# Input statistics two batches in front, later weight loads, and a selection search by two bits a round, in an eight-batch AdaLN kernel

### What does this kernel compute?

```python
xhat = (x - mean(x)) * rsqrt(var(x) + 1e-5)          # per token
h    = xhat * (1 + scale[batch]) + shift[batch]      # scale, shift from a small product with c
s    = einsum('bnd,d->bn', h, tok)                    # two tokens: 16 rows of 1024 scores
b, a, cur = -s, 0, 4.0
for _ in range(20):                                   # soft scores
    sb = (s + b) / cur
    a  = cur * (log(288) - logsumexp(sb))
    b  = -relu(s + a)
    cur = max(cur * 0.7, 0.03)
scores = exp((s + a + b) / cur)
sel_scores, sel_idx = top_k(scores, 256)              # exactly, per row
w_used = alpha * sign(w), alpha = mean|w| per row     # for the weights w1, w2 of the second block
```

### Which lines change?

Four edits, all in the setup and the selection:

- **Weights.** w1 and w2 leave ACT's queue and are issued by SP inside its loop over the batches, behind the stores of batches 1 and 2; wqk too, behind batch 2; the modulation weights behind batch 0. The eleven loads that only the main loop needs are issued by SP in the selection block. The way of the scale and shift rows through `mod_d` is put in front of x of batch 3, the second half of the rows is read behind batch 1.
- **Statistics two ahead.** In its loop over u, DVE does `offset(u+1)`, `statistics(u+2)`, both `take_turned`, `variance(u+2)`, `modulate(u)`. POOL does `power(u+2)`, `shift(u)`. ACT normalizes batch u+1, half by half, between the two `take_turned` of batch u. The columns and rows of the modulation move from batches 1 to 5 to batches 3 to 7, the signs to batches 3 to 7.
- **Soft scores.** The step no longer waits for `cm` before `cu`; the subtraction of `cm` goes into the bias of ACT's exponential.
- **Search.** Two bits a round: three counts (one in the last round), one PE product of 128x4, a maximum over the candidates kept; 16 rounds, each with two pieces of `other` work.

```diff
                 offset(0)
+                statistics(1)
+                variance(1)
                 for u in range(B):
                     if u + 1 < B:
-                        statistics(u + 1)
+                        offset(u + 1)
+                    if u + 2 < B:
+                        statistics(u + 2)
                     take_turned(2 * u)
-                    if u + 1 < B:
-                        variance(u + 1)
                     take_turned(2 * u + 1)
+                    if u + 2 < B:
+                        variance(u + 2)
                     modulate(u)
-                    if u + 1 < B:
-                        offset(u + 1)
...
                 for u in range(B):
-                    normalize(u)
-                    if u == 0:
-                        s.wait_ge(v_set, mark["md0"])
-                    take_turned(2 * u)
-                    take_turned(2 * u + 1)
+                    for h in range(2):
+                        if u + 1 < B:
+                            normalize(u + 1, h)
+                        take_turned(2 * u + h)
                     if u:
                         take_scores(u - 1)
...
+                    if u == 3:
+                        s.wait_ge(in_w1, 16)
+                    if u == 6:
+                        s.wait_ge(in_w2, 16)
...
-                    if u == 1:
+                    if u == 3:
                         t.wait_ge(in_mod, 32)
...
                 power(0)
+                power(1)
                 for u in range(B):
-                    if u + 1 < B:
-                        power(u + 1)
+                    if u + 2 < B:
+                        power(u + 2)
                     shift(u)
...
                 for it in range(1, NITER):
                     settle()
-                    step(v.tensor_scalar(cm, smax, na, None, ALU.min))
+                    step(v.tensor_scalar(cm, smax, na, -1.0 / temper[it], ALU.min, ALU.mult))
+                    give_act(v.tensor_scalar(cu, cs, na, None, ALU.min))
                     settle()
-                    give_act(v.tensor_scalar(cu, cs, na, cm, ALU.min, ALU.subtract))
-                    step(v.tensor_scalar(cmt, cm, -temper[it] * LOG_K, None, ALU.add))
+                    step(v.tensor_scalar(cmt, cm, LOG_K, None, ALU.add))
...
-                for bit in range(30, -1, -1):
+                for shift in list(range(29, 0, -2)) + [0]:
+                    nk = 4 if shift else 2
                     settle()
-                    step(v.tensor_scalar(candi, thri, 1 << bit, None, ALU.bitwise_or))
+                    step(v.scalar_tensor_tensor(out=candi[:, 0:nk], in0=digit[:, 0:nk], scalar=shift, in1=thri.broadcast_to([P, nk]),
+                                                op0=ALU.logical_shift_left, op1=ALU.bitwise_or))
                     settle()
-                    give_pe(v.tensor_scalar(m1, cw, cand, None, ALU.is_lt, ALU.add, accum_out=cnt))
+                    for k in range(1, nk):
+                        ins = v.tensor_scalar(m3[k - 1], cw, cand[:, k:k + 1], None, ALU.is_lt, ALU.add, accum_out=cnt4[:, k:k + 1])
+                    give_pe(ins)
+                    next(other, None)
                     next(other, None)
                     take_pe()
-                    step(v.tensor_scalar(acci, bank[4][:, 0:1], float(NQ), None, ALU.is_lt))
+                    step(v.scalar_tensor_tensor(out=sel4[:, 0:nk], in0=bank[4][:, 0:nk], scalar=float(NQ), in1=cand[:, 0:nk],
+                                                op0=ALU.is_lt, op1=ALU.mult))
                     settle()
-                    step(v.scalar_tensor_tensor(out=thri, in0=acci, scalar=bit, in1=thri,
-                                                op0=ALU.logical_shift_left, op1=ALU.bitwise_or))
+                    step(v.tensor_reduce(thr, sel4[:, 0:nk], AX_X, ALU.max))
```

More of the change, by code:

```diff
@@ L504, in _, with normalize @@
                 s.activation(sg, cT, ACT.Exp, scale=-1.0).then_inc(a_sig, 1)
-                for dst, name in ((w1r, "w1"), (w2r, "w2")):
-                    s.dma_start(dst, a[name].rearrange("(k p) m -> p k m", p=P)).then_inc(in_mlp, 16)
-                def normalize(u):
+                def normalize(u, h):
                     _, _, rs, nb = r_small(u)
                     s.wait_ge(r_nb, u + 1)
-                    for i in range(T):
+                    for i in range(TH * h, TH * (h + 1)):
                         x = xs[u % XB][:, i]
                         ins = s.activation(x, x, ACT.Identity, scale=rs[:, i:i + 1], bias=nb[:, i:i + 1])
-                        if i % TH == TH - 1:
-                            ins.then_inc(r_xhat, 1)
+                    ins.then_inc(r_xhat, 1)
                 def take_turned(H):
@@ L612, in _ @@
                         rows_of(1)
-                    elif 2 <= u < 6:
-                        t.wait_ge(a_rows, u - 1)
-                        rows_of(u)
+                    elif 4 <= u < 8:
+                        t.wait_ge(a_rows, u - 3)
+                        rows_of(u - 2)
             @block.gpsimd
@@ L694, in adaln_kernel @@
         pmax, smax, na, cm, cmt, part, lns, cnt, ndef, flag = (col(i) for i in range(10))
-        thr, cand, acc = (col(16 + i) for i in range(3))
-        thri, candi, acci = thr.bitcast(I32), cand.bitcast(I32), acc.bitcast(I32)
+        thr, cand, cnt4, sel4, digit = (small[:, o:o + n] for o, n in ((16, 1), (20, 4), (24, 4), (28, 4), (32, 4)))
+        thri, candi, digit = (w.bitcast(I32) for w in (thr, cand, digit))
+        m3 = (m1, m2, posm)
         row, row8 = at(arena, 2048, [P])[0:1, :], at(arena, 2176, [2 * B])[0:1, :]
@@ L762, in _ @@
                 sp.dma_start(xn[:, :, :], h_d[0:N, :].rearrange("(t p) d -> p t d", p=P)).then_inc(in_h, 16)
+                for dst, name in ((wqkv, "wqkv"), (wlo, "wlo"), (whq, "whq"), (whk, "whk"), (whv, "whv"), (who, "who"),
+                                  (win, "win"), (wv1, "wv1"), (wo1, "wo1")):
+                    sp.dma_start(dst[:, :, :], a[name].rearrange("(k p) m -> p k m", p=P)).then_inc(in_rest, 16)
+                sp.dma_start(wfo[:, :], a["wfo"]).then_inc(in_rest, 16)
+                sp.dma_start(nullk[:, :], a["nullk"]).then_inc(in_rest, 16)
                 sp.wait_ge(v_mods, 20)
@@ L878, in _ @@
                     take_act()
-                    step(v.tensor_scalar(na, lns, temper[it], cmt, ALU.mult, ALU.add))
+                    step(v.tensor_scalar(na, lns, cmt, temper[it], ALU.subtract, ALU.mult))
                 settle()
@@ L999, in _ @@
                     s.wait_ge(c_to_act, it)
-                    s.activation(cex, cu, ACT.Exp, scale=1.0 / temper[it], accum_out=part).then_inc(sum_ready, 1)
+                    s.activation(cex, cu, ACT.Exp, scale=1.0 / temper[it], bias=cm, accum_out=part).then_inc(sum_ready, 1)
                     s.wait_ge(sum_all, it)
@@ L1036, in _ @@
                 take_vec()
-                for bit in range(31):
+                for nk in 15 * (4,) + (2,):
                     take_vec()
-                    t.matmul(bank[4][:, 0:1], group, cnt, start=True, stop=True).then_inc(c_pe, 1)
+                    t.matmul(bank[4][:, 0:nk], group, cnt4[:, 0:nk], start=True, stop=True).then_inc(c_pe, 1)
                 take_vec()
```

57 lines of the change are left out of this document (34 added, 23 removed).

### What does the profiler show before the change?

One profiled execution on the slowest core, in us unless ns is written; L12 is line 12 of the kernel. 1 busy time (PEld: TensorE's weight loads), 2 busy tenths in 40 slices (PEclk: granted clock), 3 DMA queues, 4 the chain that ended last, 5 costly groups with the idle time before them and its releaser, 6 DMA issues. The chain is left out here.

```text
span 4531.3 us, 59820 instructions
## 1 busy us (share of the span) xinstructions
PE 3707.8 (82%) x19271; PEld 2088.0 (46%) x19271; DVE 2506.3 (55%) x6742; ACT 1969.1 (43%) x4531; POOL 1486.8 (33%) x1807
## 2 busy tenths in 40 slices
PE   5368568997799877997789877998789877998787
PEld 2235334465345544465344644465344644455433
DVE  5664556446472665536573575636664464726652
ACT  4223343554355442544445442644435543544433
POOL 3223342234422442224422443234412344224411
PEclk8579779998899988998899988999889978999889
DMA  7110122002300023001300013001220023000220
GB/s 247 39 32 13 43 48 55 18 11 50 90 13 23 18 44 79 15 21 43 88 21 14 20 41 90 13 23 41 65 46 14 11 50 90 13 23 18 46 56 5
DMA packets 207650, 191.30 MB, mean 42 GB/s; under 512 B 12993, under 2 KB 189377, under 8 KB 207306
## 3 DMA queue, kind: packets, MB, share of 16 engines
q1 hardware_dynamic: 198466, 170.33, 15.1%
q0 software_dynamic: 3328, 8.39, 0.7%
q10 hardware_dynamic: 5552, 8.75, 0.5%
HBM read 121.73 MB, written 65.11 MB: 41 GB/s over the span
## 5 line engine op out<-in xcount | busy, mean ns | idle before, releaser
L2295 ACT ACTIVATE arena<-pb 128x512 f32<-128x512 f32 (+3 forms) x1536 | 672.4, 491 | 346.3 <-PE pb L1527 340.0
L2380 POOL TENSOR_TENSOR arena<-arena,small 128x512 f32<-128x512 f32 x256 | 284.9, 1115 | 487.5 <-DVE small L1705 486.9
L2124 ACT ACTIVATE arena<-arena,small 128x256 f32<-128x256 f32 x512 | 256.0, 500 | 428.3 <-DVE small L1688 423.8
L2544 POOL TENSOR_SCALAR_AFFINE_SELECT arena<-arena 128x256 f32<-128x256 f32 x512 | 219.4, 431 | 623.2 <-ACT arena L2295 620.7
L1979 DVE TENSOR_REDUCE arena<-pb 128x1 f32<-128x512 f32 x512 | 333.6, 682 | 119.0 <-PE pb L1502 117.1
L1544 PE MATMUL pb<-arena,v 128*17 128x512 f32 (+3 forms) x3072 | 373.5, 513 | 25.9 <-POOL arena L2544 17.9
L1527 PE MATMUL pb<-arena 98*128 98x512 bf16 (+3 forms) x1152 | 351.6, 343 | 15.5 <-ACT arena L2295 10.5
L1688 DVE CUSTOM_DVE_ANT_0 arena<-pb,wmask 128x256 f32<-128x256 f32 x512 | 196.1, 420 | 248.7 <-PE pb L1244 237.5
L1971 DVE TENSOR_REDUCE arena<-pb 128x4 f32<-128x512 f32 x256 | 173.0, 688 | 229.0 <-PE pb L1493 195.0
L1244 PE MATMUL pb<-arena 128*128 128x256 f32 x1024 | 284.5, 403 | 6.3 <-issue 4.9
L1622 PE MATMUL pb<-xh,w1T 128*128 128x512 f32 x512 | 264.4, 658 | 8.6 <-DVE xh L1845 8.6
(11 more groups left out here) (354 smaller groups left out, 7698.2 us busy)
## 6 DMA issues: line engine op xcount, KB each, us to landing
split_q<-arena SPq DMA_DIRECT2D x384, 64.0 KB
arena<-split_q SPq DMA_DIRECT2D x64, 384.0 KB, 4.4
split_k<-arena SPq DMA_DIRECT2D x192, 64.0 KB
arena<-split_k SPq DMA_DIRECT2D x24, 384.0 KB, 14.5
xn<-h_d SPq DMA_DIRECT2D x8, 1024.0 KB
xt<-in_x SPq DMA_DIRECT2D x16, 512.0 KB, 3.9
heavy_d<-arena SPq DMA_DIRECT2D x8, 1024.0 KB, 13.3
xn<-heavy_d SPq DMA_DIRECT2D x8, 1024.0 KB, 5.5
```

Source lines behind the costliest of these rows:

```text
L2124: ins = s.activation(pm[n % 3][:, j], sm[n % 2][:, j], ACT.Exp, bias=nmx[:, 2 * sl + j:2 * sl + j + 1], scale=-1.0, accum_out=sml[:, 2 * s ...
L2295: s.activation(pp[pn % 4][:, h % 2, 0:w_], bank[n % 3][:, 0:w_], ACT.Exp).then_inc(a_exp1, 1)
L2380: g.tensor_tensor(pm[n % 3], pm[n % 3], rcl[:, 2 * sl:2 * sl + 2].unsqueeze(2).broadcast_to([P, 2, 2 * P]), ALU.mult).then_inc(p_norm0, 1)
L2544: g.affine_select(out=p2, in_=p2, pattern=[[0, 2], [1, P]], compare_op=ALU.is_ge, fill=0.0, base=0, channel_multiplier=-1).then_inc(p_tri, 1)
```

### How fast was the old version?

| | us |
|---|---|
| median of 3 runs | 4534.14 (4528.21 to 4534.41) |
| the profiled execution | 4533.02 |
| its span | 4531.3 |
| setup | 0 to about 135 |
| selection | about 135 to 275 |
| main loop | from about 275 |
| busy, of the span | PE 82%, DVE 55%, ACT 43%, POOL 33% |

### What happened to the run time?

The edit hardly moved the run time (-0.31%).

The changed kernel takes 4511.4 us (median of 16 runs, 4503.8 to 4522.5), the kernel before 4525.4 (16 runs beside them, 4518.2 to 4534.4): ratio 0.9969, 95% interval 0.9960 to 0.9979, so 14.0 us less (9.5 to 18). The profiled execution took 4512.3 us, its span is 4510.5. The forecast was 4521 (4508 to 4532), worked out against a profiled execution of 4533.0 that, as the larger sample shows, lay 7.6 us above its kernel's median.

The account below looks back on a forecast made before the run. It took the setup as bound by a DMA hole, then by nearly equal DVE, ACT and PE, and the selection by one dependent chain. Search -13.1, soft scores -2.2, setup +3.0 make -12.3 on 4533.0: 4521 us (4508 to 4532).

Parts of the forecast that it names:

- M0: Setup: DVE's first modulation, forecast at 27.7 us, 24 us earlier than 51.66.
- The port lock: Setup: power waits for DVE's modulation (3.7 us), offset for POOL's shift (4.5 us), so modulations come 13.4 us apart.
- Rival 1: Setup: power or offset isn't held, their tiles being small; last modulation at 103.9, total 4500 us; chance 0.12.
- Batch 3: Setup: PE's columns (6.14 us) and the rows behind them add 6 us to this batch's period.
- bursts at the lower level: Setup: 1.3 us added for PE's bursts of work that begin at the lower clock level.
- The search: Selection: two bits a round, rounds of 2.15 us, sum 36.8 us, a gain of 13.1 us (11 to 14.5).
- Long pairs: Search: the three normalization pairs of other work (about 1.45 us each) exceed DVE's free time by 0.7, 2.1 us together.
- tight pairs: Search: 0.5 us added to its sum for tight pairs of other work.
- The soft scores: Selection: cu no longer waits for cm and has one operand less, 0.16 us a step; gain 2.2 us (1 to 3.6).
- The loads: Setup and selection: later weight loads cost nothing; at 8 us periods w1 and x of batch 6 come within some us of need.
- Rival 2: Search: each round waits for both pieces of other work, 2.85 us; gain 4.3, total 4530 us; chance 0.04.
- Rival 3: Main loop: same instructions, but an earlier start may fall otherwise; four more long batches give 4545 us; chance 0.04.

Follow-up runs that it names:

- Experiments 1 to 3: Three one-change kernels on the changed kernel: var_early, offset_columns, and one with GpSimd's shift put ahead of its power (4515.9 us, one run).
- var_early: Changed kernel with DVE's variance(u+2) moved between the two take_turned of batch u; 4495.6 us, ratio 0.9925 to the kernel before.
- casts_late: var_early with the casts of identb and cmask (and the copy of modc) behind the offset instead of ahead of it; 4499.4 us, one run.
- setup_only: Kernel before with only the change's setup and weight loads, search and soft scores as before; 4530.2 us, ratio 1.0004.
- spread: signs_late with PE's columns split over batches 3, 4, 5 and all rows moved between turn and dots; 4489.2 us, ratio 0.9912 to the kernel before.
- loads_early: casts_late with loads of modulation weights, w1, w2 and wqk1 issued at the start behind x of batch 4; 4501.0 us, ratio 0.9935 to the kernel before.
- signs_late: var_early with both casts where DVE waits for batch 1's power, and signs of w1 one batch later; 4493.9 us, ratio 0.9914 to the kernel before.
- offset_columns: Changed kernel with the 128x8 offset written as eight 128x1 operations with one tensor input each; 4502.5 us, one run.
- no_bias: Changed kernel whose soft-score exponential has no bias operand and a constant scale, sums not the reference's; 4513.2 us, one run.

### Why was the prediction right, and where it wasn't?

- **M0** was put at 27.7 and came at 27.86, in part by luck. x of batch 0 came at 12.12, not 11.5, and the stretch behind `offset(1)` (statistics, two copies, variance) made up for it: it took 4.8 us (23.06 to 27.86), not 5.2.
- **The port lock**, the step on which the forecast stood against 4500, held: powers 3.62 (3.7), offsets 4.47 (4.5), from batch 2 to 7, periods of 13.0 (13.4). Experiments 1 to 3 show it by its order, its form and its place in the chain. One of the rows given for it, the one at 968.77, is of an operation with one tensor input: it shows that such a one is held too, and nothing of the two-input form. Rival 1, the offset that gets through, fell; its price was near: it put the last modulation at 103.9. var_early, where of the offsets only that of batch 2 is held, has it at 106.87, and casts_late, where only the cast of `cmask` is held, as the rival has it, at 103.90. That this is the rival's figure to the tenth is partly luck, since ACT waited for w1 there.
- **Batch 3** was mis-sized, in the term "PE's columns and the rows behind them add 6 to the period": they added 10.0, since the columns took 8.11 us for 6.14 and the dots 6.19 for 3.59, at granted clocks of 0.66 and 0.57. The three periods ahead of it were 0.4 us shorter each than forecast, which took back 1.2. The 1.3 us that I had added for bursts at the lower level were too few, and so the setup ended 4.9 us later, not 3. In the other trace of this setup with all else as before (setup_only) it ended level with the kernel before (135.41). The honest term would have been a range of 0 to 5 us from the clock alone; the bounds given, -5 to +8, held it.
- **The search** brought 14.3, not 13.1. Long pairs cost 0.53 us each, not 0.7, and tight pairs nothing in place of 0.5.
- **The soft scores** brought 1.3, not 2.2: the step that failed is one that isn't there. I counted `cu` with one operand less, and not that the operand goes to ACT's exponential, 0.09 us a step. Without it the gain would have been 3.2 us, above my value.
- **The loads** cost nothing, as said, but for 2.11 us at w1; that they would come within some us of their need at periods of 8 us was borne out by var_early, casts_late and spread.
- **Rival 2** (rounds of 2.85) fell. **Rival 3** (a longer main loop) did not come about, but what it rests on is real: the same main loop lasts anything from 4242 to 4262 us.
- **The total.** -10.7 us in the head, -12.3 forecast; the errors of the terms, +1.9, -1.2 and +0.9, partly cancel. In the two profiled executions the kernels lie 20.7 us apart, of which 10.0 are in the main loop, which the change doesn't touch. The medians are 14.0 apart, with an interval that holds 10.7. What the remaining 3.3 us are, if they are anything, stays open.

### What carries over to other kernels?

When VectorE and GpSimd hand small tiles to each other between long elementwise instructions, look in the timeline at who starts first: an instruction a few hundredths of a us late at the port can wait for the other's whole length, and everything queued behind it waits too. Issue the small producer half a microsecond ahead of the long instruction, or give the small consumer a form that gets through: here eight operations on one column each did, while a cast and a 128x8 operation with one tensor input were held. And before a stall is counted as a gain, ask what will set the period once it is gone; here the 24 us were lost again in five periods of 13 us and one of 23, and one moved line in the rewritten setup was worth 15 to 20 us, where the rewrite without it was worth nothing.

### What did the runs show of the hardware that I had not expected?

- GpSimd's power does not keep the port for its whole length. In the earlier trace rows it began 0.56 us ahead of the modulation and neither was longer for it (1.65 and 2.28 us, ending 1.19 us before the modulation did); in the changed kernel two casts of DVE at 30.07 and 30.21 took 0.22 and 0.21 us while the power stood at 28.03 to 31.65, and such a cast can be held (casts_late). That it needs the port only at its start is the simplest reading; no run shows the moment.
- A start of 0.05 us behind the shift can go either way: in casts_late the cast was held for 4.58 us, in loads_early, with the same gap, it took 0.22 and the shift 4.68 in place of some 4.5:

```profile
29.85 4.68 POOL L625 TENSOR_TENSOR arena<-arena,w1T 128x2048 f32<-128x2048 f32 x1 [1.27 <-DVE arena L458]
...
29.90 0.22 DVE L488 CAST cmask<-small 128x128 bf16<-128x128 f32 x1
```

- Small operations with one tensor input can be held behind GpSimd too: 128x8 (0.55 us for 0.17 in signs_late, 0.53 in loads_early) and 128x2 (0.82 us at 968.77); eight of 128x1 were not (offset_columns).
- A bias tile makes ACT's 128x128 exponential 0.09 us longer (401 against 309 ns).
- The same 48 matmuls of the columns took from 5.7 to 8.4 us over these traces, at granted clocks from 0.95 to 0.63. The setup of the changed kernel ended at 135.41, 136.93 or 139.98 us (setup_only, no_bias, changed) with no change of its code.
